# A mixed recurrence and attention kernel: the transfers of Q to the scratch and back are begun by ScalarE instead of SyncE

## The chip, the core and the metric

The kernel runs on one core of a Trainium2 chip. The metric is the device time of one execution in microseconds (us), lower being better. Five engines have instruction streams of their own: TensorE (PE, its weight loads shown as PEld), VectorE (DVE), ScalarE (ACT), GpSimd (POOL) and SyncE (SP). They meet only at semaphores. Sixteen DMA engines move the data; a transfer is begun by an instruction of one of the streams.

## The reference, cut to what matters

Eight sequences (B = 8) of 256 tokens by 512 features go through two layers. Sequences do not depend on each other.

```python
# layer 0: token shift, five mixed streams, a recurrence for each head, a gated output, a small FFN
xn = _ln(x, ln1_w, ln1_b);  sx = _token_shift(xn, state[:, i1])
x5 = xn[:, :, None] + sx[:, :, None] * (maa_stack + xxx)
w  = jnp.exp(-jnp.exp(time_decay + jnp.tanh(x5[:, :, 1] @ decay_w1) @ decay_w2))
r, k, v = ...Wr, ...Wk, ...Wv;   g = jax.nn.silu(x5[:, :, 4] @ Wg.T)
def step(s, rkvw):                      # 32 heads of 16 x 16 state
    a = k_t[:, :, :, None] * v_t[:, :, None, :]
    out = jnp.einsum('bhk,bhkd->bhd', r_t, u * a + s)
    return (a + w_t[:, :, :, None] * s, out)
x = x + att * g @ Wo.T;   ...;   x = x + rr * (kk @ ffn_Wv.T)
# layer 1: attention of 32 query heads over 8 key heads of the context, head size 16
q = hidden_state @ Wq + bq;  k, v = context @ Wk + bk, context @ Wv + bv
attn = jax.nn.softmax(q k^T * scale + mask);   out = attn v @ Wo + bo
x = layernorm(out + hidden_state) * gamma + beta
```

## The kernel before, in words

The loop `for b in range(B)` treats one sequence a turn, as a software pipeline over three. In `loop(b, a, n)` of each engine the recurrence of sequence b is finished, the attention of the sequence before (a = b - 1) runs, and the projections of the next one (n = b + 1) are made. In `tail(b, a, n, m)` follow the output projection and the FFN of b, the key, value and query projections of b, and the first steps of sequence n's recurrence. The order on each engine is written out by hand; PE's small jobs within a loop stand in the table `PIECES`, the attention's ticks in `TICKS`.

The recurrence is cut into 16 units a sequence (`UNITS`). Unit u works in a buffer of `AB`, of which there are four (`NAB`), and goes through these hands:

- SP loads the values of the unit, broadcast from the DRAM scratch `v_scratch` (`unit_in`, L224). It may do so once PE has reduced unit u - 4 (semaphore `red`).
- ACT copies the initial state into the buffer (`initial`, L596, semaphore `begin`), once the load has landed.
- The product with k is made by DVE (L838) or, for units 8 to 14 of sequences 1 to 7 (`POOLED`), by POOL (L478).
- DVE runs the scan over the tokens (`recurrence`, four instructions at L860), then multiplies by r (`times_r`, L873), for which it waits for `begin`.
- PE sums the heads (`reduce`, L1245).

`K0` = 5: the tail of turn b - 1 treats units 0 to 4 of sequence b, the loop of turn b units 5 to 15. So unit 5 is the first of a turn, and unit 8, the fourth, is the first whose product is POOL's and comes with the first tick of the attention (`FIRST` = 3).

Q has to change its layout between its projection and the scores. ACT scales it from PSUM (L701) and rounds it to a high part in `kT` (L704, semaphore `q_hi`); DVE makes the low part in `rT` (L1069, `q_lo`). Both parts go out to the DRAM scratch `q_scratch` and are read back into `Q4` (named Q in the rows), 16 partitions at a time: `queries_out` has 2 x 4 transfers of 128 KB (L323), `queries_in` 2 x 4 of 256 KB (L334), of which the first four wait until the high part has landed in the scratch, the last four for the low part. PE's first scores of a turn wait for `q4_in`.

All transfers of the kernel before are begun by SP, in the order of its stream, on one queue. At the end of a turn stand `queries_out(b)`, `queries_in(b)` and `freed("Wq", b)`; then the next turn begins with `x_again`, `prev_of`, `freed("WvT", n)`, the load of unit 8 (`following`) and `values_out(n)` (L278). `freed(w, b)` loads into the ring of four weight slots what comes next there, once PE is through with weight w: for `"Wq"` that is the load of WgT for the sequence after next (in most turns), for `"WvT"` the load of WoT.

On ACT the last instructions of a turn are L701, L704 and `initial(n, 5)`, the copy for unit 5; the next turn begins with the copy of the values projection (L563), which waits for PE and for DVE's use of the old values.

Of the kernel before, what the change touches and what calls it, by code (L numbers as in the profile page):

```python
# [5 lines left out]
F32 = mybir.dt.float32  # L6
# [6 lines left out]
H, HS = 32, 16  # L13
# [11 lines left out]
AUNITS = TT * KVH  # L25
# [31 lines left out]
for _b in range(B):  # L57
# [18 lines left out]
    sc_ps=2 * AUNITS, neg_low=AUNITS, neg=AUNITS, pr=AUNITS, pt_ps=AUNITS, pt=AUNITS, pv=AUNITS, ot=SETS, ot_ps=SETS, at=SETS,  # L76
# [4 lines left out]
def build(nc, d):  # L81

    ctx = ExitStack()
    with ctx:
        def sb(name, shape, dt=F32):
            return ctx.enter_context(nc.sbuf_tensor(name, shape, dt))
# [28 lines left out]
        kT, rT, wT, g = ([sb(f"{n}{i}", [P, C, T]) for i in range(2)] for n in ("kT", "rT", "wT", "g"))  # L115
# [9 lines left out]
        Q4 = sb("Q4", [P, H // 2, T], F32R)  # L125
# [15 lines left out]
        qscr = nc.dram_tensor("q_scratch", (2, 2 * HS, H // 2, T), F32, kind="Internal").ap()  # L141
        wvscr = nc.dram_tensor("wv_scratch", (P, C, E), F32, kind="Internal").ap()

        sem = {n: ctx.enter_context(nc.semaphore("s_" + n)) for n in PER}
# [14 lines left out]
        def count(name, b, k):  # L159

            return b * PER[name] + k

        def past(name, b, k):

            return b >= 0 and count(name, b, k) > 0
# [24 lines left out]
        def _(sp):  # L190
# [16 lines left out]
            def freed(name, b):  # L207

                i = USES.index((name, b)) + NW
                if i < len(USES):  # L210
                    weight_in(*USES[i])
# [102 lines left out]
                        at_ = h2 * 64 + part * 16  # L314
                        sp.dma_start(K4[at_:at_ + 16, h2, :, :].bitcast(F32), kscr[part % 2]).then_inc(sem["k4_in"], 16)

            def queries_out(b):
                for part, (signal, src) in enumerate((("q_hi", kT[b % 2]), ("q_lo", rT[b % 2]))):
                    if past("q4_in", b - 1, 128):
                        sp.wait_ge(sem["q4_in"], count("q4_in", b - 1, 128))  # L320
                    sp.wait_ge(sem[signal], count(signal, b, 1))
                    for l in range(4):
                        sp.dma_start(qscr[part].rearrange("r (c l) t -> l r c t", l=4)[l],  # L323
                                     src[l * 32:l * 32 + 32, :, :]).then_inc(sem[signal + "_out"], 16)

            def queries_in(b):
                for part, out in enumerate(("q_hi_out", "q_lo_out")):
                    sp.wait_ge(sem[out], count(out, b, 64))
                    if past("sc_ps", b - 1, 2 * AUNITS):
                        sp.wait_ge(sem["sc_ps"], count("sc_ps", b - 1, 2 * AUNITS))  # L330
                    for h2 in range(2):
                        for again in range(2):
                            at_ = h2 * 64 + part * 32 + again * 16
                            sp.dma_start(Q4[at_:at_ + 16, :, :].bitcast(F32),  # L334
                                         qscr[part, h2 * HS:h2 * HS + HS]).then_inc(sem["q4_in"], 16)

            def result_out(a):
                sp.wait_ge(sem["y_done"], count("y_done", a, 1))
                sp.dma_start(d["out"][a], at[:]).then_inc(sem["y_out"], 16)
# [34 lines left out]
            for b in range(B):  # L374
                a, n, m = b - 1, b + 1 if b + 1 < B else None, b + 2 if b + 2 < B else None
                x_again(b)
                if m is not None:
                    prev_of(m)
                for i in range(STEPS):
                    if n is not None:  # L380
                        if i == 0:
                            freed("WvT", n)
                        if i == 1:
                            values_out(n)
                            freed("WkT", n)
                        if i == 5:
                            freed("WrT", n)
                    if i == 8:
                        context_in(b, n)
                    if i == 3 and b >= 2:  # L390
                        result_out(b - 2)
                    following(b, K0 + i)
                if n is not None:
                    freed("WgT", n)
                    following(n, 0)
                if b > 0:
                    mask_in(b)
                if m is not None:
                    state_of(m)
                keys_out(b)  # L400
                keys_in(b)
                if n is not None:
                    following(n, 1)
                freed("WoT", b)
                if m is not None:
                    x_of(m)
                if a >= 0:
                    freed("Wo1", a)
                freed("fWkT", b)
                if n is not None:  # L410
                    following(n, 2)
                freed("fWrT", b)
                if n is not None:
                    following(n, 3)
                freed("fWvT", b)
                if n is not None:
                    following(n, 4)
                queries_out(b)
                queries_in(b)
                freed("Wq", b)  # L420
            result_out(B - 2)
            result_out(B - 1)
# [100 lines left out]
        def _(act):  # L523
# [92 lines left out]
            def turned(a, j):  # L616
# [7 lines left out]
                if 0 <= j - 2 < AUNITS and (j - 2) % 4 == 3:  # L624
# [3 lines left out]
                        act.wait_ge(sem["ot_ps"], count("ot_ps", a, (j - 2) // 4))  # L628
                    sc.copy(OT[:], ps[:, 5, :]).then_inc(sem["ot"], 1)

            def loop(b, a, n):
                for i in range(STEPS):
                    u = K0 + i
                    ticks = TICKS[i] if a is not None else []
                    for j in ticks[0:1]:
                        exps(a, j)
                        turned(a, j)
                    for j in ticks[1:2]:
                        exps(a, j)
                    if n is not None:  # L640
                        for name in PIECES[i]:
                            piece(n, name)
                    if i == STEPS - 1:
                        sc.activation(spare[:], eps_gn[:], ACT.Sqrt)
                    for j in ticks[1:2]:
                        turned(a, j)
                    next_initial(b, u)
                    for j in ticks[2:]:
                        exps(a, j)
                        turned(a, j)  # L650
                act.wait_ge(sem["scan"], count("scan", b, UNITS))
                for q in range(NQ):
                    act.wait_ge(sem["att"], count("att", b, q + 1))
                    ins = sc.activation(kT[b % 2][:, q, :], att_fm[:, q, :], ACT.Square)
                ins.then_inc(sem["sq"], 1)

            def tail(b, a, n, m):
# [44 lines left out]
                                        scale=QSCALE)  # L702
                st.then(ins)
                sc.copy(kT[b % 2][:].bitcast(F32R), wT[b % 2][:]).then_inc(sem["q_hi"], 1)  # L704
                if n is not None:
                    initial(n, 5)

# [798 lines left out]
```

## Time and profile before

| | |
|---|---|
| time, median of 3 runs (lowest to highest) | 1567.72 us (1563.62 to 1571.6) |
| profiled execution: its own time / its span | 1569.68 us / 1567.5 us |
| busy PE / DVE / ACT / POOL | 1239.7 (79%) / 1163.6 (74%) / 580.3 (37%) / 269.9 (17%) us |
| transfers of queue 1 | 214.98 MB, 56.2% of the engines' time |
| the chain that ended last: DMA / SP's queue | 15% / 5% |

The span runs from the first to the last instruction of the profiled execution. Busy time is summed over the span; an engine may well be 74% busy and still wait at the one place in a turn that sets the pace. The chain of waits follows the work back from its last instruction and names what released each step. A turn of the steady state takes some 178 us.

### The profile page before, as it was taken

To read this page: it belongs to the slowest core of one execution; us is meant where nothing else is said; L and a number is where in the kernel's file an instruction comes from. 1 tells how busy PE (TensorE), PEld (TensorE's weight loads), DVE (VectorE), ACT (ScalarE), POOL (GpSimd) and SP (SyncE) were. 2 spreads that over 40 slices of the span, in tenths; PEclk is the share of its full clock that TensorE was granted. 3 is DMA by queue.
4 is the path that set the end of the run, shared out by engine and by line. 5 is a ranking of instruction groups with operands and counts; after the bars stand their busy time and mean duration, and the time that the engine had idled before them with its cause. 6 is when DMAs were issued, how large, how long until landed. Compare 5 with 4: busy or idle time off the path is not lost.

```text
span 1567.5 us, 17736 instructions
## 1 busy us (share of the span) xinstructions
PE 1239.7 (79%) x6144; PEld 815.3 (52%) x6144; DVE 1163.6 (74%) x2488; ACT 580.3 (37%) x1198; POOL 269.9 (17%) x152
## 2 busy tenths in 40 slices
PE   6657689778978799688988799788987894569365
PEld 5535447455655557454665557554564543345242
DVE  4579978578867879678878889578877877584243
ACT  1201211473226611473226621463116620472073
POOL 3111002230123111230122111230113100220000
PEclk9879789899988999999988999799998997699689
DMA  7635578627593477726593477726693467524500
GB/s 286 157 68 175 128 152 137 208 68 142 166 213 105 110 182 130 229 64 132 173 214 109 115 171 139 225 64 129 181 192 130 105 154 144 148 48 114 76 18 14
DMA packets 59193, 216.11 MB, mean 138 GB/s; under 512 B 9312, under 2 KB 23904, under 8 KB 46560
## 3 DMA queue, kind: packets, MB, share of 16 engines
q1 hardware_dynamic: 59104, 214.98, 56.2%
q8 instruction: 49, 0.80, 0.2%
q14 instruction: 40, 0.33, 0.1%
HBM read 195.03 MB, written 19.92 MB: 137 GB/s over the span
## 4 chain that ended last, share of the span: by engine, by line
PE 33%; DVE 19%; issue 18%; DMA 15%; SPq 5%; ACT 5%; POOL 5%; POOLq 0%; DVEq 0%
DMA AB<-v_scratch 11%; PE ps L1119 11%; PE ps L1126 8%; DVE AB L860 7%; PE ps L1276 4%; DMA x_in_t<-in_x 3%; PE ps L1302 3%; POOL AB L478 3%; DVE SM L914 2%; DVE AB L873 2%; ACT PT L623 2%; SPq L323 2%; PE ps L1161 1%; PE ps L1245 1%; POOL X L469 1%
## 5 line engine op out<-in xcount | busy, mean ns | idle before, releaser
L860 DVE TENSOR_TENSOR_SCAN AB<-wT,s,AB 128x255 f32<-128x255 f32 x512 | 361.4, 767 | 80.1 <-POOL AB L478 78.1
L914 DVE CUSTOM_DVE_ANT_0 SM<-ps,mask_t 128x256 f32<-128x256 f32 x512 | 185.2, 419 | 124.9 <-PE ps L1263 124.6
L1119 PE MATMUL ps<-X,ring 128*128 128x256 f32 x1024 | 256.9, 411 | 6.0 <-POOL X L469 6.0
L1119 PEld LDWEIGHTS ps<-X,ring 128*128 128x128 f32 x1024 | 209.2, 208 | 56.6 <-issue 17.7
L612 ACT ACTIVATE SM<-SM,nmax 128x256 f32<-128x256 f32 x512 | 217.6, 498 | 51.3 <-DVE nmax L914 51.1
L1276 PE MATMUL ps<-ident,SM 128*128 128x128 f32 x1024 | 152.5, 297 | 96.4 <-ACT PT L623 62.3
L1276 PEld LDWEIGHTS ps<-ident,SM 128*128 128x128 f32 x1024 | 124.6, 153 | 150.6 <-ACT SM L612 84.1
L1126 PE MATMUL ps<-ring,SM 128*128 128x512 f32 x384 | 182.9, 630 | 19.5 <-DVE SM L991 18.3
L469 POOL TENSOR_TENSOR X<-X,xnT_t 128x1024 f32<-128x1024 f32 x40 | 97.3, 2432 | 451.4 <-DVE X L802 451.4
L478 POOL TENSOR_TENSOR AB<-AB,kT 128x1020 f32<-128x1020 f32 x49 | 115.6, 2359 | 338.4 <-DVE AB L873 170.6
L1263 PE MATMUL ps<-K,Q 128*128 128x512 f32 x256 | 113.6, 512 | 68.7 <-issue 50.0
L873 DVE TENSOR_TENSOR AB<-AB,rT 128x1024 f32<-128x1024 f32 x128 | 156.3, 1221 | 9.9 <-ACT AB L596 5.5
L623 ACT COPY PT<-ps 128x1024 f32<-128x1024 f32 x128 | 128.0, 1000 | 29.2 <-PE ps L1276 29.2
L1119 PE MATMUL ps<-SM,ring 128*128 128x256 f32 x512 | 120.7, 396 | 20.2 <-DVE SM L1059 12.6
L1245 PE MATMUL ps<-AB,pick 128*32 128x256 f32 x1024 | 86.2, 418 | 62.9 <-DVE att_fm L881 33.2
L1126 PEld LDWEIGHTS ps<-ring,SM 128*128 128x128 f32 x384 | 75.2, 200 | 109.5 <-issue 108.2
L1119 PEld LDWEIGHTS ps<-SM,ring 128*128 128x128 f32 x512 | 100.5, 199 | 43.2 <-issue 28.9
L458 POOL TENSOR_TENSOR rs<-ve,half 128x1 f32<-128x1 f32 (+1 forms) x40 | 32.6, 815 | 484.7 <-DVE ve L1018 266.6
L838 DVE TENSOR_TENSOR AB<-AB,kT 128x1020 f32<-128x1020 f32 x79 | 94.4, 1196 | 11.7 <-DMA AB<-v_scratch 11.7
L1263 PEld LDWEIGHTS ps<-K,Q 128*128 128x128 f32 x256 | 47.9, 217 | 91.4 <-issue 53.5
L1245 PEld LDWEIGHTS ps<-AB,pick 128*32 128x32 f32 x1024 | 23.1, 112 | 114.1 <-issue 75.2
L1161 PE MATMUL ps<-th_t,mw 128*128 128x256 f32 x320 | 79.3, 391 | 3.0 <-DVE X L802 1.3
(119 smaller groups left out, 1302.1 us busy)
## 6 DMA issues: line engine op xcount, KB each, us to landing
AB<-v_scratch SPq DMA_DIRECT2D x128, 512.0 KB
Q<-q_scratch SPq DMA_DIRECT2D x64, 256.0 KB, 10.7
x_in_t<-in_x SPq DMA_DIRECT2D x16, 512.0 KB, 16.1
ring<-in_WkT SPq DMA_DIRECT2D x8, 1024.0 KB, 10.6
ring<-in_WrT SPq DMA_DIRECT2D x8, 1024.0 KB, 10.4
ring<-in_WgT SPq DMA_DIRECT2D x8, 1024.0 KB, 18.2
ring<-in_WoT SPq DMA_DIRECT2D x8, 1024.0 KB, 21.5
ring<-in_fWkT SPq DMA_DIRECT2D x8, 1024.0 KB, 4.9
```

The costliest lines, as they stand in the source:

```text
L469: gp.tensor_tensor(x5[:], x5[:], xnT[:, :, 1:T + 1], ALU.add).then_inc(sem["x5"], 1)
L478: gp.tensor_tensor(ab, ab, kT[b % 2][:, c:c + 1, 0:T - 1].to_broadcast([P, DH, T - 1]), ALU.mult).then_inc(sem["kvp"], 1)
L612: ins = sc.activation(SM[:, (j + 1) % 2, h, :], SM[:, (j + 1) % 2, h, :], ACT.Exp, scale=-1.0, bias=nmax[:, j % 2, h:h + 1])
L623: sc.copy(PT[(j - 1) % NPT][:], fm["B"]).then_inc(sem["pt"], 1)
L860: ins = vv.tensor_tensor_scan(state, wT[b % 2][:, c, 0:T - 1], state, s0[:, b % 2, c, q * DH + k:q * DH + k + 1], ALU.mult, ALU.add)
L873: vv.tensor_tensor(state, state, rT[b % 2][:, c:c + 1, :].to_broadcast([P, DH, T]), ALU.mult).then_inc(sem["y"], 1)
L914: ins = vv.tensor_tensor_reduce(out=SM[:, (j + 1) % 2, h, :], in0=sps, in1=mask[:, j // KVH, :], scale=-1.0, scalar=3.0e38, op0=ALU.add, o ...
L1119: ins = mm(out[:, c, :], w[:, k, c * P:(c + 1) * P], x[:, k, :], start=(k == 0), stop=(k == C - 1))
L1126: ins = mm(out[:, i, :], x[:, k, i * P:(i + 1) * P], w[:, k, :], start=(k == 0), stop=(k == C - 1))
L1245: ins = mm(ps[j * H:(j + 1) * H, 4, 0:T], pick[:, c, 0:H], AB[:, (b * UNITS + u) % NAB, j, :], start=(c == 0), stop=(c == C - 1))
L1263: mm(tm["A"][:, h, :], Q4[:, 2 * kv + h, qt * P:(qt + 1) * P], K4[:, :, kv, :], start=True, stop=True).then_inc(sem["sc_ps"], 1)
L1276: ins = nc.tensor.transpose(tm["B"][:, t, h * P:(h + 1) * P], SM[:, j % 2, h, t * P:(t + 1) * P], ident[:])
```

## The change

`queries_out` and `queries_in` are written into ACT's stream with the same waits, transfers and semaphores, and called there between the rounding of Q (L704) and `initial(n, 5)`. They are gone from SP's. The transfers then go through ACT's own queue; everything else stays on SP's.

```diff
@@ block.sync
-            def queries_out(b): ...
-            def queries_in(b): ...
@@
                 if n is not None:
                     following(n, 4)
-                queries_out(b)
-                queries_in(b)
                 freed("Wq", b)
@@ block.scalar
+            def queries_out(b):
+                for part, (signal, src) in enumerate((("q_hi", kT[b % 2]), ("q_lo", rT[b % 2]))):
+                    if past("q4_in", b - 1, 128):
+                        act.wait_ge(sem["q4_in"], count("q4_in", b - 1, 128))
+                    act.wait_ge(sem[signal], count(signal, b, 1))
+                    for l in range(4):
+                        act.dma_start(qscr[part].rearrange("r (c l) t -> l r c t", l=4)[l],
+                                     src[l * 32:l * 32 + 32, :, :]).then_inc(sem[signal + "_out"], 16)
+
+            def queries_in(b):
+                for part, out in enumerate(("q_hi_out", "q_lo_out")):
+                    act.wait_ge(sem[out], count(out, b, 64))
+                    if past("sc_ps", b - 1, 2 * AUNITS):
+                        act.wait_ge(sem["sc_ps"], count("sc_ps", b - 1, 2 * AUNITS))
+                    for h2 in range(2):
+                        for again in range(2):
+                            at_ = h2 * 64 + part * 32 + again * 16
+                            act.dma_start(Q4[at_:at_ + 16, :, :].bitcast(F32),
+                                         qscr[part, h2 * HS:h2 * HS + HS]).then_inc(sem["q4_in"], 16)
@@ tail of block.scalar
                 sc.copy(kT[b % 2][:].bitcast(F32R), wT[b % 2][:]).then_inc(sem["q_hi"], 1)
+                queries_out(b)
+                queries_in(b)
                 if n is not None:
                     initial(n, 5)
```

SP's stream at the end of a turn and the beginning of the next, before:

```order
L205 DMA ring<-in_WrT 128x2048
L224 DMA AB<-v_scratch 128x1x1024
L323 DMA q_scratch<-kT 128x1x256 x4
L323 DMA q_scratch<-rT 128x1x256 x4
L334 DMA Q<-q_scratch 16x4096 x8
L205 DMA ring<-in_WgT 128x2048
L251 DMA x_in_t<-in_x 128x1024
L259 DMA prev<-in_prev 128x8
L205 DMA ring<-in_WoT 128x2048
L224 DMA AB<-v_scratch 128x1x1024
```

And the same place now:

```order
L205 DMA ring<-in_WrT 128x2048
L224 DMA AB<-v_scratch 128x1x1024
L205 DMA ring<-in_WgT 128x2048
L251 DMA x_in_t<-in_x 128x1024
L259 DMA prev<-in_prev 128x8
L205 DMA ring<-in_WoT 128x2048
L224 DMA AB<-v_scratch 128x1x1024
```

The 16 transfers of Q are gone from between the load of unit 7 and that of WgT; the last row is the load of unit 8.

ACT's stream at the same place, before (the first L596 is the copy for unit 4, the next for unit 5, the last for unit 6):

```order
L596 COPY AB<-s 128x4
L701 ACTIVATE wT<-ps,bq 128x256 x4
L704 CAST kT<-wT 128x1024
L596 COPY AB<-s 128x4
L563 COPY vT<-ps 128x4x256
L596 COPY AB<-s 128x4
```

And now (the line numbers of ACT's stream are 22 lower ahead of the moved functions and 2 lower behind them):

```order
L574 COPY AB<-s 128x4
L699 ACTIVATE wT<-ps,bq 128x256 x4
L702 CAST kT<-wT 128x1024
L615 DMA q_scratch<-kT 128x1x256 x4
L615 DMA q_scratch<-rT 128x1x256 x4
L626 DMA Q<-q_scratch 16x4096 x8
L574 COPY AB<-s 128x4
L541 COPY vT<-ps 128x4x256
L574 COPY AB<-s 128x4
```

The 16 transfers stand ahead of the copy for unit 5, and so do their waits: for DVE's low part, and for both parts to land in the scratch. In the last turn nothing stands behind them but the exponentials of the last attention.

## Rows read from the trace of the kernel before

**Rows 1.** The page: shares of the chain that ended last, by line.
```profile
DMA AB<-v_scratch 11%; PE ps L1119 11%; PE ps L1126 8%; DVE AB L860 7%; PE ps L1276 4%; DMA x_in_t<-in_x 3%; PE ps L1302 3%; POOL AB L478 3%; DVE SM L914 2%; DVE AB L873 2%; ACT PT L623 2%; SPq L323 2%; PE ps L1161 1%; PE ps L1245 1%; POOL X L469 1%
```

**Rows 2.** Waits, whole span: who for whom, us in total, times, longest.
```profile
DVE AB L860 <- POOL AB L478: 78.1, 16, 11.3
...
SPq L321 <- ACT kT L704: 107.2, 7, 28.0
```

**Rows 3.** Timeline of DVE: start us, us, instruction, [idle before <- released by].
```profile
289.06 1.39 DVE L860 TENSOR_TENSOR_SCAN AB<-wT,s,AB 128x255 f32<-128x255 f32 x2 [10.03 <-POOL AB L478]
...
611.11 1.22 DVE L873 TENSOR_TENSOR AB<-AB,rT 128x1024 f32<-128x1024 f32 x1
...
645.99 2.67 DVE L860 TENSOR_TENSOR_SCAN AB<-wT,s,AB 128x255 f32<-128x255 f32 x4 [11.35 <-POOL AB L478]
...
653.39 2.67 DVE L860 TENSOR_TENSOR_SCAN AB<-wT,s,AB 128x255 f32<-128x255 f32 x4 [0.30 <-POOL AB L478]
```

**Rows 4.** Timeline of POOL: the products of units 8 and 9.
```profile
643.61 2.35 POOL L478 TENSOR_TENSOR AB<-AB,kT 128x1020 f32<-128x1020 f32 x1 [12.13 <-DMA AB<-v_scratch]
650.99 2.36 POOL L478 TENSOR_TENSOR AB<-AB,kT 128x1020 f32<-128x1020 f32 x1 [5.04 <-DMA AB<-v_scratch]
```

**Rows 5.** Timeline of SP's queue, 606 to 654 us.
```profile
606.31 2.58 SPq L323 DMA_DIRECT2D q_scratch<-kT  x4
...
611.56 3.78 SPq L334 DMA_DIRECT2D Q<-q_scratch  x8
615.39 0.42 SPq L205 DMA_DIRECT2D ring<-in_WgT  x1
...
616.80 0.43 SPq L205 DMA_DIRECT2D ring<-in_WoT  x1
617.27 0.63 SPq L224 DMA_DIRECT2D AB<-v_scratch  x1
618.02 13.07 SPq L278 DMA_DIRECT2D v_scratch<-vT  x4
...
631.62 4.50 SPq L224 DMA_DIRECT2D AB<-v_scratch  x2
```

**Rows 6.** DMA in stretches of 4 us: engines' busy time, clock, DMA share, GB/s.
```profile
604.00:608.00 4.00, 4.00 (x20) 3.54 (x19) 2.36 (x4) 2.30 (x6) 0.00 (x0) 1.00 0.10 24
...
616.00:620.00 4.00, 4.00 (x28) 3.20 (x21) 4.00 (x6) 0.00 (x0) 0.00 (x0) 1.00 0.97 115
...
632.00:636.00 4.00, 3.18 (x18) 2.02 (x19) 2.64 (x16) 0.39 (x1) 0.00 (x0) 1.00 1.03 421
...
644.00:648.00 4.00, 2.59 (x10) 2.10 (x10) 2.01 (x4) 4.00 (x10) 1.95 (x1) 0.50 0.49 143
```

**Rows 7.** Landing of L323's transfers (first) and L334's, 600 to 660 us.
```profile
DMA to landing us min/median/max: 2.4/2.5/2.5
...
DMA to landing us min/median/max: 4.7/10.5/16.3
```

**Rows 8.** Timeline of ACT, 603 to 616 us.
```profile
603.59 1.57 ACT L701 ACTIVATE wT<-ps,bq 128x256 f32<-128x256 f32 x4 [11.08 <-issue]
605.19 1.04 ACT L704 CAST kT<-wT 128x1024 fp32r<-128x1024 f32 x1
606.14 0.19 ACT L596 COPY AB<-s 128x4 f32<-128x4 f32 x1
614.66 1.01 ACT L563 COPY vT<-ps 128x1024 f32<-128x1024 f32 x1 [8.33 <-PE ps L1119]
```

**Rows 9.** Timeline of PE: spreading of stream W, then the reductions of units 4 and 5.
```profile
613.70 1.89 PE L1161 MATMUL ps<-th_t,mw 128*128 128x256 f32 x8
615.52 1.07 PE L1245 MATMUL ps<-AB,pick 128*32 128x256 f32 x16
```

**Rows 10.** The last boundary between turns: SP's queue, then DVE.
```profile
1324.81 4.28 SPq L224 DMA_DIRECT2D AB<-v_scratch  x3
...
1340.45 0.42 DVE L914 CUSTOM_DVE_ANT_0 SM<-ps,mask_t 128x256 f32<-128x256 f32 x1 [9.22 <-PE ps L1263]
...
1350.15 2.67 DVE L860 TENSOR_TENSOR_SCAN AB<-wT,s,AB 128x255 f32<-128x255 f32 x4 [6.57 <-POOL AB L478]
```

More of the change, by code:

```diff
@@ L315, in keys_in @@
                         sp.dma_start(K4[at_:at_ + 16, h2, :, :].bitcast(F32), kscr[part % 2]).then_inc(sem["k4_in"], 16)
[L317 to L335, printed above, removed]
             def result_out(a):
```

## Prediction, made before the changed kernel ran

> **What bounds the kernel now.** I read the page's chain of waits first. Beside PE's matmuls, its largest line is a transfer, the unit loads AB<-v_scratch, with 11% of the span [rows 1]. The table of waits then says who pays: DVE's scans waited 78.1 us for POOL's products, in 16 waits of up to 11.3 us [rows 2]. Where these are, DVE's timeline shows: one long wait a turn, before the scan of unit 8, from 10.03 us at 289 us to 11.35 us at 645.99 us [rows 3]. Six of the seven boundaries between turns have one of 10.0 to 11.4 us, the last has 6.57 us [rows 10]. POOL in turn had waited 12.13 us for the load of that unit, landed at 643.6 us [rows 4]. So at this place DMA sets the pace.
>
> Why it lands so late stands in SP's queue and in the DMA stretches. SP could not begin the load of WgT at 603.5 us, when PE had done with Wq (ACT's L701, which waits for the same matmuls, started at 603.59 [rows 8]), since the 16 transfers of Q stood ahead. Between turns SP waited 107.2 us at L321 for ACT's rounded Q, in 7 waits [rows 2]. At 606.31 it began the writes, at 611.56 the reads, and came to WgT at 615.39; the load of unit 8 went out at 617.27 [rows 5] and landed 26.3 us later. Meanwhile the DMA engines did next to nothing from 604 to 608 us (share 0.10), then were full while the reads of Q came through at only 115 GB/s (share 0.97), where the weights behind them went at 421 GB/s [rows 6]. The 2.10 MB of Q reads at 115 GB/s are 18.2 us of all sixteen engines, and the last of them, issued at 614.9, landed 16.3 us later, at 631.2 [rows 5, 7]. In one queue WgT, x, WoT and unit 8 come behind that.
>
> **What leaves SP.** 16 issues, 606.31 to 615.34, 9.0 us with their waits [rows 5], and the wait for `q_hi`. WgT (1.05 MB) and x (0.52 MB) are then issued at about 603.7 instead of 615.4. At 421 GB/s they are 3.7 us of engine time, and it falls into the idle stretch before 608 us. WoT then waits for PE's projection of the values, done at 613.7 (PE's next instruction begins there [rows 9]), and unit 8 for the reduction of unit 4.
>
> **What comes to ACT.** The same 16 issues, 8 at 0.64 us (2.58 / 4, with the gaps) and 8 at 0.47 (3.78 / 8) [rows 5], with two waits for landings of 2.4 to 2.5 us [rows 7]. ACT has rounded Q at 606.2 [rows 8]; on SP the sequence took until 615.3, so ACT is free at about 615.5. No row shows an issue by ACT. From below it costs what SP's does, as the same queue hardware would; from above I allow 1.0 us each (the dearest issue of SP that waits for nothing is 0.63 us [rows 5], so this is half as much again), and ACT is free at about 622. I take SP's price, the nearest row. The writes meet x's load for about a microsecond (x is 0.52 MB / 421 GB/s = 1.2 us); that may push their landing by as much, and I leave it in the range.
>
> What stands behind these issues on ACT is the copy for unit 5 (606.14 before) and then L563, which was not due before 614.66 [rows 8]. DVE's L873 of unit 5 waits for that copy. It ran at 611.11 [rows 3]; now it can run at 615.5 + 0.2 = 615.7, so DVE stands still for 4.6 us. PE's spread for stream W at 613.70 [rows 9] hangs on the DVE instruction behind (L802), so PE, POOL and the issue of unit 8 move by the same 4.6 us, the last to about 621.5.
>
> **What covers the 4.6 us.** DVE's own wait of 11.35 us before unit 8. DVE was ready for that scan at 645.99 - 11.35 = 634.64 and now is at 639.2. Without any stall of the load the turn gains at most 11.35 - 4.6 = 6.7 us.
>
> **When unit 8 lands.** Bounds from both sides. If all transfers share the engines with no overlap at all, only the 3.7 us moved into the idle stretch count: landing at 643.6 - 3.7 = 639.9, product until 642.3, gain 3.7 us. If unit 8 passes the slow reads of Q (which leave most of the engines' rate unused: 115 of 421 GB/s), it lands before 637 and the product is ready when DVE is: gain 6.7 us. I take 637.5, since WoT can go between the Q reads and unit 8 right behind them: the scan at 639.9, gain 6.1 us. Then comes unit 9. Its load was issued at 631.62, after 13.07 us in which SP's writes of v_scratch had been held up in the full queue [rows 5], and landed at 650.9 [rows 4]. With 3.7 us of work done early and part of the reads of Q overlapped I take 646; its scan follows at 646 + 2.4 = 648.4 at the earliest against 653.39 [rows 3]. So a turn gains about 5.0 us, within 3.7 and 6.7.
>
> The Trainium skill, page "DMA: Bandwidth & Descriptors", section "Queues, rings and completion order", says that each DMA engine takes turns between the queues it has work for, a packet at a time. By that, unit 8 and WoT need not wait behind Q, which is the higher bound above.
>
> **Q itself.** It landed at 631.2, DVE's L914 now comes at 631.8 + 4.6 = 636.4. So Q may land 5 us later than before and cost nothing. Even with WoT's 2.5 us (1.05 MB at 421 GB/s) taken from it, it lands at 633.7.
>
> **The last boundary** (1310 to 1350 us). Nothing is projected for a next sequence, and the loads of units 8 to 10 went out together at 1324.81 only since SP was held by Q [rows 10]. They will go out early. But there DVE waited 9.22 us for the scores, thus for Q, until 1340.45 and then 6.57 us for the product of unit 8 [rows 10]. The second wait goes. The first grows, because the early loads (fWrT, x and unit 8, 2.10 MB, 5.0 us at 421 GB/s) run beside the writes of Q: by 0 to 5 us, of which I take 4. That leaves 2.5 us. In turn 7 nothing is behind Q on either engine: 0.
>
> **The sum.** 6 boundaries x 5.0 + 2.5 = 32.5 us. Against the profiled execution's own 1569.68 that is 1537.2. The median of the runs shown is 1.96 us lower, so 1567.72 - 32.5 = 1535 us. PE's clock, at 0.50 after the wait and 1.00 before it [rows 6], may be low for less long; I count nothing for it.
>
> **Rivals.** A, no overlap (chance 0.17): engines as busy as at 616 us (share 0.97) gain nothing from a second queue, so only the early 3.7 us count: 6 x 3.7 + 1 = 23 us, 1545. Against it: the bytes per second at that share are a quarter of what other transfers reach. The skill's same page, section "Issuing engines are not separate DMA queues", speaks for A: transfers begun by different engines run on the same DMA engines, and spreading them saves issue time only. The trace cannot decide it, having one data queue.
>
> B, the hold of ACT eats the gain (0.10): with issues at about 0.9 us, or writes that land late beside x, ACT is free at 620 to 622 and DVE's new stall is about as long as the old wait: within 5 us of before, 1567.
>
> C, slower (0.14): the hold passes the cover. It decides at the point where DVE is ready for unit 8 later than 645.99, thus when ACT is free after 615.5 + 6.7 = 622.2 us; that needs 16 issues at 1.0 us or landings of 6 us each instead of 2.5. At 1.3 us an issue, 16 x (1.3 - 0.57) = 12 us more hold, each of the six boundaries loses 12 - 6.7 = 5 us: 1567.7 + 6 x 5 = 1598 (7 us more if the last boundary also loses). For it: no row shows ACT issuing. Against it: 7 us of margin.
>
> D, more than forecast (0.10): the full 6.7 us at six boundaries, 5 at the last, and 5 or more from PE's clock: 1567.7 - 50 = 1518.
>
> **The numbers.** Forecast 0.49 (its own range 1527 to 1544), A 0.17, B 0.10, C 0.14, D 0.10. A difference under about 0.5% (7.8 us) can't be told from none. Faster: 0.49 + 0.17 + 0.10 = 0.76. Same: B and a small part of C, 0.12. Slower: 0.12. The range, 1520 to 1574, leaves out most of C and part of D.
>
> **What would show it.** DMA share between 604 and 608 us of a turn near 0.8 instead of 0.10; WgT issued some 12 us before ACT's last Q transfer; on ACT the copy for unit 5 some 9.3 us behind L702; a new wait of DVE for ACT before L873 of unit 5, 4.6 us long at seven boundaries; the wait before unit 8's scan down from 10-11 us to 0 to 3; POOL's product for unit 9 starting some 5 us earlier in the turn; two queues with data, of which ACT's has 25 MB (8 x 3.1). The prediction is wrong in its core if the new wait of DVE is over 10 us, if the load of unit 8 still takes over 20 us to land, or if DVE's wait moves to L914, thus to Q.

## The result and the profile after

| | before | after |
|---|---|---|
| time, median of 9 runs each | 1570.44 us | 1558.36 us |
| lowest to highest | 1563.62 to 1577.86 | 1552.58 to 1562.75 |
| ratio, 95% interval | | 0.9913 (0.9886 to 0.9939) |
| profiled execution: own time / span | 1569.68 / 1567.5 us | 1562.75 / 1560.6 us |

The change makes the kernel faster, by 0.9%, some 12 to 14 us. The forecast was 32.5 us: the sign was right, the size more than twice too large. The profiled execution of the changed kernel is the slowest of its nine, so the two profiled executions differ by only 6.9 us.

The page of the changed kernel, its queues and the shares of its chain by line:

```profile
q1 hardware_dynamic: 47840, 189.80, 47.8%
q10 hardware_dynamic: 11264, 25.17, 9.6%
...
PE ps L1119 12%; DVE AB L860 7%; PE ps L1126 7%; PE ps L1276 5%; DMA x_in_t<-in_x 4%; DMA AB<-v_scratch 3%; PE ps L1302 3%; PE ps L1161 3%; PE ps L1245 3%; DVE SM L914 2%; ACT PT L601 2%; DVE AB L873 2%; POOL AB L456 2%; ACTq L615 2%; ACTq L626 1%
```

The transfers of Q are on a queue of their own, and the unit loads' share of the chain fell from 11% [rows 1] to 3%. ACT's issues, which were on no chain before, are on it now. The table of waits, DVE's rows (us in total, times, longest):

```profile
DVE AB L873 <- ACT AB L574: 47.2, 16, 5.9
...
DVE AB L860 <- POOL AB L456: 21.1, 13, 3.5
```

DVE's wait for POOL's products fell from 78.1 to 21.1 us [rows 2]: 57 us of waiting went, but 47 us of a wait for ACT came, 35 us of it in the seven waits for the copy for unit 5. Where the rest is, the turn from 603 us shows, the one of [rows 3 to 9]. ACT's timeline, then SP's queue, then the landings of L615's transfers and of L626's:

```profile
603.01 2.55 ACTq L615 DMA_DIRECT2D q_scratch<-kT  x4
605.66 3.10 ACTq L615 DMA_DIRECT2D q_scratch<-rT  x4
609.92 3.62 ACTq L626 DMA_DIRECT2D Q<-q_scratch  x8
613.59 0.20 ACT L574 COPY AB<-s 128x4 f32<-128x4 f32 x1 [10.66 <-issue]
```

```profile
600.22 0.32 SPq L205 DMA_DIRECT2D ring<-in_WgT  x1
...
610.58 0.33 SPq L205 DMA_DIRECT2D ring<-in_WoT  x1
621.08 0.59 SPq L224 DMA_DIRECT2D AB<-v_scratch  x1
621.79 2.05 SPq L278 DMA_DIRECT2D v_scratch<-vT  x4
```

```profile
DMA to landing us min/median/max: 2.9/3.4/5.0
...
DMA to landing us min/median/max: 4.3/15.8/20.9
```

WgT is issued ahead of Q, as forecast. An issue by ACT costs about what SP's does (2.55 us for four writes and 3.62 for eight reads, against 2.58 and 3.78 [rows 5]; the second four writes took 3.10 on ACT). The copy for unit 5 ran 10.6 us behind the start of the writes, where the forecast had 9.3: the writes took up to 5.0 us to land, 2.5 before [rows 7]. Q's last transfer landed at 634 us, 31 us into the turn against 25 before. Unit 8's load was issued at 621.08, 18.1 us into the turn where it was 11.0 before.

What followed on PE and on DVE, with the stretches of 4 us around it (busy time of PE, PEld, DVE, ACT and POOL, then the granted clock, DMA share, GB/s):

```profile
616.23 3.78 PE L1161 MATMUL ps<-th_t,mw 128*128 128x256 f32 x8 [5.68 <-DVE X L802]
619.94 1.94 PE L1245 MATMUL ps<-AB,pick 128*32 128x256 f32 x16
```

```profile
601.00:605.00 4.00, 4.00 (x21) 3.52 (x20) 2.36 (x4) 1.89 (x4) 0.00 (x0) 1.00 0.91 323
...
613.00:617.00 4.00, 0.77 (x2) 0.68 (x3) 3.18 (x3) 0.20 (x1) 0.75 (x1) 0.80 0.81 158
617.00:621.00 4.00, 4.00 (x20) 2.44 (x22) 3.90 (x7) 1.11 (x2) 1.43 (x1) 0.50 1.09 190
```

```profile
613.82 1.22 DVE L873 TENSOR_TENSOR AB<-AB,rT 128x1024 f32<-128x1024 f32 x1 [5.94 <-ACT AB L574]
...
633.45 1.23 DVE L802 TENSOR_TENSOR X<-ps,sx_t 128x1024 f32<-128x1024 f32 x1 [1.86 <-PE ps L1161]
...
641.43 2.67 DVE L860 TENSOR_TENSOR_SCAN AB<-wT,s,AB 128x255 f32<-128x255 f32 x4 [1.35 <-POOL AB L456]
```

DVE stood still for 5.94 us behind ACT's copy, PE for 5.68 us behind DVE. Then PE's clock was granted at 0.50 (1.2 GHz) where it had been 1.00 (2.4 GHz): the spread of stream W took 3.78 us instead of 1.89 and the reductions 1.94 instead of 1.07 [rows 9]. PE had no idle time left in this stretch, so these 2.8 us came on top of the stall: DVE reached its first L914 8.75 us later in the turn than before (34.3 us after the making of Q's low part against 25.5). The wait before unit 8's scan fell from 11.35 us [rows 3] to 1.35, but the scan began only 1.2 us earlier in the turn (38.5 against 39.7).

At unit 9 even that was gone: its scan came 47.3 us into the turn, against 47.1 before. PE's rows, then POOL's, then DVE's:

```profile
640.13 4.99 PE L1119 MATMUL ps<-X,ring 128*128 128x256 f32 x16
644.96 1.04 PE L1276 MATMUL ps<-ident,SM 128*128 128x128 f32 x8
```

```profile
645.97 2.37 POOL L456 TENSOR_TENSOR AB<-AB,kT 128x1020 f32<-128x1020 f32 x1 [4.57 <-DMA AB<-v_scratch]
```

```profile
646.27 0.42 DVE L914 CUSTOM_DVE_ANT_0 SM<-ps,mask_t 128x256 f32<-128x256 f32 x1 [0.83 <-PE ps L1263]
...
648.53 0.42 DVE L914 CUSTOM_DVE_ANT_0 SM<-ps,mask_t 128x256 f32<-128x256 f32 x1 [0.80 <-PE ps L1263]
...
650.25 2.66 DVE L860 TENSOR_TENSOR_SCAN AB<-wT,s,AB 128x255 f32<-128x255 f32 x4
```

POOL had the product of unit 9 ready at 648.3, and DVE did not wait for it. DVE had waited twice for PE's scores instead, and the first of them stood on PE behind the matmuls of L1119. Before, PE had done those matmuls while DVE waited for unit 8, in 3.72 us from 634.33; now they ran from 640.13, in 4.99 us.

Counted from the making of Q's low part (L1069), for the first six boundaries of each profiled execution, means of times in DVE's timeline, in us:

| kernel | L873 of unit 5 | first L914 (wait before) | scan of unit 8 (wait before) | scan of unit 9 | scan of unit 11 |
|---|---|---|---|---|---|
| before | 4.8 | 25.9 (0.3) | 39.4 (10.5) | 46.8 | 67.3 |
| after | 10.0 | 32.8 (0.0) | 37.7 (1.8) | 46.5 | 65.6 |
| e1 | 4.8 | 31.5 (6.0) | 37.6 (3.0) | 45.3 | 64.3 |
| e2 | 4.8 | 26.2 (0.7) | 36.1 (6.9) | 43.6 | 64.2 |
| e3 | 7.4 | 28.9 (0.0) | 39.5 (7.6) | 47.0 | 67.5 |
| e4 | 4.8 | 29.3 (3.8) | 34.5 (2.1) | 45.0 | 62.2 |
| e5 | 9.9 | 32.2 (1.6) | 38.5 (3.3) | 45.8 | 66.4 |
| e6 | 4.8 | 26.7 (1.2) | 33.9 (4.1) | 44.2 | 61.1 |
| e7 | 4.8 | 25.7 (0.1) | 35.5 (6.7) | 46.1 | 63.6 |
| e8 | 5.7 | 26.4 (0.0) | 39.2 (9.8) | 46.8 | 67.0 |
| e9 | 4.8 | 26.0 (0.5) | 33.3 (4.2) | 40.3 | 60.4 |
| e10 | 4.8 | 27.6 (2.2) | 34.3 (3.6) | 41.3 | 61.0 |
| e11 | 9.9 | 33.8 (0.0) | 36.9 (0.0) | 47.1 | 66.2 |
| e12 | 10.0 | 30.7 (0.0) | 34.0 (0.4) | 45.0 | 62.7 |

At units 8 and 11 a boundary gains 1.7 us in the mean, at unit 9 only 0.3. Seven times 1.7 would be the 12 us between the medians, but that agreement is luck: in these two executions the seven turns from one L1069 to the next, added up, gained 5.5 us. Some of the 1.7 us is lost again later in the turn; where, stays open.

### The profile page after: what moved, and what is told of

It reads as the page before. It is cut to its first block, busy times and chain, and to the rows that moved or that the text cites. A ratio compares the mean times of both kernels' runs of the same rounds, so it can differ in the third digit from the quotient of the medians.

```text
span 1560.6 us, 17736 instructions
## 1 busy us (share of the span) xinstructions
PE 1238.3 (79%) x6144; PEld 814.7 (52%) x6144; DVE 1165.3 (75%) x2488; ACT 581.5 (37%) x1198; POOL 270.1 (17%) x152
## 4 chain that ended last, share of the span: by engine, by line
PE 37%; DVE 20%; issue 19%; DMA 9%; ACT 6%; POOL 4%; ACTq 3%; SPq 1%; POOLq 0%; DVEq 0%
PE ps L1119 12%; DVE AB L860 7%; PE ps L1126 7%; PE ps L1276 5%; DMA x_in_t<-in_x 4%; DMA AB<-v_scratch 3%; PE ps L1302 3%; PE ps L1161 3%; PE ps L1245 3%; DVE SM L914 2%; ACT PT L601 2%; DVE AB L873 2%; POOL AB L456 2%; ACTq L615 2%; ACTq L626 1%
## 5 line engine op out<-in xcount | busy, mean ns | idle before, releaser
L860 DVE TENSOR_TENSOR_SCAN AB<-wT,s,AB 128x255 f32<-128x255 f32 x512 | 362.1, 768 | 23.2 <-POOL AB L456 21.1
L914 DVE CUSTOM_DVE_ANT_0 SM<-ps,mask_t 128x256 f32<-128x256 f32 x512 | 185.3, 419 | 124.7 <-PE ps L1263 124.3
L1119 PE MATMUL ps<-X,ring 128*128 128x256 f32 x1024 | 250.8, 404 | 6.0 <-POOL X L447 6.0
L1119 PEld LDWEIGHTS ps<-X,ring 128*128 128x128 f32 x1024 | 205.1, 204 | 54.4 <-issue 17.6
L1276 PE MATMUL ps<-ident,SM 128*128 128x128 f32 x1024 | 148.6, 293 | 64.3 <-ACT PT L601 62.2
L873 DVE TENSOR_TENSOR AB<-AB,rT 128x1024 f32<-128x1024 f32 x128 | 156.1, 1220 | 50.5 <-ACT AB L574 47.2
L1263 PE MATMUL ps<-K,Q 128*128 128x512 f32 x256 | 108.8, 494 | 60.3 <-issue 36.8
L1245 PE MATMUL ps<-AB,pick 128*32 128x256 f32 x1024 | 89.6, 433 | 70.2 <-DVE att_fm L881 41.0
L601 ACT COPY PT<-ps 128x1024 f32<-128x1024 f32 x128 | 128.0, 1000 | 34.5 <-PE ps L1276 34.5
L1119 PE MATMUL ps<-SM,ring 128*128 128x256 f32 x512 | 119.3, 393 | 19.6 <-DVE SM L1059 12.0
L1119 PEld LDWEIGHTS ps<-SM,ring 128*128 128x128 f32 x512 | 99.8, 197 | 41.9 <-issue 28.1
L1161 PE MATMUL ps<-th_t,mw 128*128 128x256 f32 x320 | 89.9, 430 | 31.7 <-DVE X L802 30.0
L1161 PEld LDWEIGHTS ps<-th_t,mw 128*128 128x128 f32 x320 | 65.9, 213 | 51.6 <-DVE X L802 32.8
## 6 DMA issues: line engine op xcount, KB each, us to landing
ring<-in_WkT SPq DMA_DIRECT2D x8, 1024.0 KB, 10.5
ring<-in_WrT SPq DMA_DIRECT2D x8, 1024.0 KB, 10.6
```

The lines of the kernel that those rows point to most:

```text
L601: sc.copy(PT[(j - 1) % NPT][:], fm["B"]).then_inc(sem["pt"], 1)
L860: ins = vv.tensor_tensor_scan(state, wT[b % 2][:, c, 0:T - 1], state, s0[:, b % 2, c, q * DH + k:q * DH + k + 1], ALU.mult, ALU.add)
L873: vv.tensor_tensor(state, state, rT[b % 2][:, c:c + 1, :].to_broadcast([P, DH, T]), ALU.mult).then_inc(sem["y"], 1)
L914: ins = vv.tensor_tensor_reduce(out=SM[:, (j + 1) % 2, h, :], in0=sps, in1=mask[:, j // KVH, :], scale=-1.0, scalar=3.0e38, op0=ALU.add, o ...
L1119: ins = mm(out[:, c, :], w[:, k, c * P:(c + 1) * P], x[:, k, :], start=(k == 0), stop=(k == C - 1))
L1161: ins = mm(fm["C"][:, c, :], mw2[:, SLOT[s], c * P:(c + 1) * P], th[:, STREAM[s][0], :], start=True, stop=True)
```

## The experiments

Each was timed in rounds with the kernel before. First series, before 1569.8 us.

**e1_copy_first**: the changed kernel with ACT's copy ahead of the transfers.

```diff
+                if n is not None:
+                    initial(n, 5)
                 queries_out(b)
                 queries_in(b)
-                if n is not None:
-                    initial(n, 5)
```

> The changed kernel, with ACT's copy for unit 5 put ahead of the 16 transfers of Q instead of behind them; ACT is held as long as before, but nobody waits for it in that time. Theory T1 (the hold of ACT ate the gain: DVE stood 4.7 to 5.9 us before L873 of unit 5, PE idled 5.7 us behind it and then ran at half clock): the stall is gone, L1161 takes 1.9 us again and not 3.8, and each of the seven boundaries gains 3 to 5 us: about 1540 us, 1.0 to 1.5% under the changed kernel. Rival R1 (the load of unit 8 still lands too late, since Q's reads and the loads share the DMA engines): DVE's stall is gone but its wait for unit 8 is 6 to 9 us again, and the time stays at 1558 us within 4.

Measured: 1546.0 us, ratio 0.9853 (0.9822 to 0.9884). The stall before L873 is gone, and 9 us of time with it, 0.6% where T1 had expected 1.0 to 1.5%; so the hold did eat part of the gain. R1 was wrong: the wait for unit 8 was 3.0 us in the mean, not 6 to 9. What neither had named took the rest: a wait of DVE for the scores, thus for Q, stood in the stall's place, 3.4 to 9.5 us at these boundaries. DVE's timeline in the same turn:

```profile
635.86 0.42 DVE L914 CUSTOM_DVE_ANT_0 SM<-ps,mask_t 128x256 f32<-128x256 f32 x1 [9.22 <-PE ps L1263]
...
640.31 2.67 DVE L860 TENSOR_TENSOR_SCAN AB<-wT,s,AB 128x255 f32<-128x255 f32 x4 [1.31 <-POOL AB L456]
```

In that turn Q took up to 23.8 us to land, against 16.3 before [rows 7].

**e2_loads_first**: the kernel before, one queue, WgT, x and prev ahead of Q.

```diff
+                freed("Wq", b)
+                if b + 1 < B:
+                    x_again(b + 1)
+                    if b + 3 < B:
+                        prev_of(b + 3)
                 queries_out(b)
                 queries_in(b)
-                freed("Wq", b)
```

(At the beginning of a turn `x_again` and `prev_of` are then left for the first turn alone.)

> The kernel before (all transfers on SP's queue), with the loads of WgT, x and prev begun ahead of the transfers of Q. ACT is not held and there is no second queue. T1 and R1 both expect the 3.7 us of engine time that falls into the idle stretch, at six or seven boundaries: 1570 - 24 = 1546 us. Rival R2 (PE's own work sets the pace behind unit 8, so that an earlier unit 8 brings little): 1.5 us a boundary or less, 1560 us or more.

Measured: 1543.83 us, 0.9829 (0.981 to 0.9849), as expected to 2 us. The early loads are worth 3.3 us a boundary at unit 8, all that the second queue had been credited with in rival A. R2 is out. Moving three loads ahead of Q in SP's stream gives twice what the change gives.

**e3_hold_only**: the kernel before, with the hold of ACT alone.

```diff
+                if n is not None:
+                    act.wait_ge(sem["q_lo_out"], count("q_lo_out", b, 64))
                 if n is not None:
                     initial(n, 5)
```

> The kernel before (all transfers on SP's queue), with one wait added: ACT waits for the landing of the low part of Q in the scratch before its copy for unit 5. So it has the hold of the changed kernel, some 7 to 8 us, and nothing else of it. T1: DVE stalls by some 3 us before L873 of unit 5, and its wait of 11 us for unit 8 covers that, together with PE's slower matmuls: no change, 0 to 5 us slower. R2 (PE's own work sets the pace): PE's shift comes through, 3 us or more at each boundary, 1590 us or more.

Measured: 1571.72 us, 1.001 (0.9994 to 1.0026). DVE's timeline:

```profile
613.00 1.23 DVE L875 TENSOR_TENSOR AB<-AB,rT 128x1024 f32<-128x1024 f32 x1 [2.47 <-ACT AB L596]
...
645.00 2.67 DVE L862 TENSOR_TENSOR_SCAN AB<-wT,s,AB 128x255 f32<-128x255 f32 x4 [6.68 <-POOL AB L478]
```

A stall of 2.5 us, grown to 4.1 us at the first L914 of this turn behind PE's slower spread (L1163, 3.50 us), is paid by the wait for unit 8, which fell to 6.68 us. The hold costs nothing as long as the load is late; once the load is early it costs time, 9 us in e1. It had been priced against the old wait, which the same change was to remove.

**e4_unit8_first**: e1, and the load of unit 8 ahead of WoT.

```diff
-                        if i == 0:
-                            freed("WvT", n)
...
                     following(b, K0 + i)
+                    if i == 0 and n is not None:
+                        freed("WvT", n)
```

> The copy for unit 5 ahead of Q's transfers, as in e1, and besides the load of unit 8 ahead of that of WoT on SP's queue. T1: nothing of the wait for unit 8 is left, 6 to 8 us a boundary, about 1522 us. R1: this is the first kernel in which unit 8 lands in time, so the gain over e1 is large, 4 us or more a boundary. R2: no more than 1.5 us a boundary against the kernel before, 1558 us.

Measured: 1533.87 us, 0.9752 (0.9729 to 0.9775): 12 us under e1, or 1.7 us a boundary, where R1 had said 4 or more and T1 1522 us. DVE's rows show why: Q's landing still held DVE 3.8 us and unit 9 came late behind the weights.

Second series, before 1568.26 us. By then three things were known to end at almost the same time in the changed kernel: DVE behind the hold, unit 8 and Q.

**e5_pe_busy**: the changed kernel, PE kept busy in its idle time.

```diff
                 if name == "spW":
+                    if n >= 2:
+                        pe.wait_ge(sem["q_hi"], count("q_hi", n - 2, 1))
+                        for _ in range(9):
+                            mm(ps[0:H, 2, 0:T], pick[:, 0, 0:H], mw2[:, 0, 0:T], start=True, stop=True)
                     pe.wait_ge(sem["x5m"], count("x5m", n, 2))
```

> The changed kernel, with nine matmuls into a free stretch of PSUM put ahead of PE's wait for the spread of stream W, at six boundaries. They fill about 4.3 of the 4.4 to 5.7 us that PE stands idle behind DVE's stall, and nothing reads them. Theory T2 (part of the lost gain is PE's clock: after the idle stretch the spread took 3.8 us instead of 1.9 and the reductions 1.9 instead of 1.1): the spread takes 1.9 us again, DVE is ready for unit 8 2 to 3 us earlier, and what comes of it is 1 to 2.5 us a boundary: 1545 to 1552 us. Rival R3 (the clock's loss is covered, the landing of unit 8 or of Q ends last anyway): the spread is fast, the time stays at 1558 us within 3.

Measured: 1551.1 us, 0.9883 (0.9858 to 0.9909). Against the changed kernel's 0.9913 that is 0.3% with overlapping intervals: not decided by the time. The median lies in T2's range (1545 to 1552) and below R3's (1558 within 3), so R3 can't be called right. The trace is that of the slowest of the six executions (1557.21 us). In it the spread took 1.99 us again, and in four of six turns DVE was at its first L914 after 30.2 to 30.9 us instead of 31.8 to 34.3; but there the wait for unit 8 grew to 3.2 to 4.2 us, and in the other two Q held DVE 4.4 and 4.8 us. So the mechanism of R3, the landings covering what the clock gives, is seen in that execution, and which theory has the time stays open here.

**e6_sp_unit8**: e2 and e4's second edit, on one queue.

> All transfers on SP's queue, WgT, x and prev ahead of Q's, and besides the load of unit 8 ahead of that of WoT. In the kernel with the early loads alone DVE still waited 6.9 us for unit 8, behind 1.05 MB of WoT. If that wait is the queue's order alone, it falls by the 2.5 us of WoT at each boundary: 1543.8 - 17 = 1527 us. If unit 8 lands late for another reason, or unit 9 then takes over, 1540 us.

Measured: 1532.15 us, 0.9751 (0.9727 to 0.9776). The wait for unit 8 fell by 2.7 us, as the queue's order said, but 3.1 us then stood before unit 9, so the time lies between the two expected, 1527 and 1540. The same time as e4, without ACT or a second queue.

**e7_after_q**: e4, with SP waiting for Q.

```diff
+                    if i == 0 and b > 0:
+                        sp.wait_ge(sem["q4_in"], count("q4_in", b - 1, 128))
                     following(b, K0 + i)
```

> The kernel with the copy for unit 5 and the load of unit 8 first, with SP waiting for Q's landing before it begins the load of unit 8 and all behind it, so that Q's reads share the DMA engines with nothing. Theory T3 (reads of Q that share the engines land later, and so the scores of a turn): DVE's wait of 4.4 us before its first L914 of a turn goes, Q lands 25 us behind the making of its low part instead of 29 to 34, unit 8 lands at about 29 us; 2 us or more a boundary are gained: about 1520 us. Rival: sharing costs Q nothing that matters, and holding the loads back by 15 us costs as much as it gives: 1534 us within 4, or slower, since the ring of weights and unit 9 come late.

Measured: 1547.75 us, 0.9864 (0.9845 to 0.9884). T3's mechanism is borne out: with nothing beside it the last read of Q landed after 15.4 us in the turn from 594 us and after 16.5 us at most in the whole execution (e4: 20.1), and DVE's wait before its first L914 fell from 3.8 to 0.1 us. Its time was wrong, and the rival's "or slower" right: unit 8, begun only then, had DVE wait 6.7 us. In this kernel the earlier Q costs more, in a later unit 8, than it gives.

**e8_writes_only**: the eight writes begun by ACT, the eight reads by SP.

```diff
 (in SP's stream)
                 if n is not None:
                     following(n, 4)
+                queries_in(b)
                 freed("Wq", b)
 (in ACT's stream)
                 queries_out(b)
-                queries_in(b)
```

> Half of the change: ACT begins the eight writes of Q to the scratch, SP the eight reads back, at their old place ahead of WgT. ACT is held only until the last write is issued, some 5.8 us, so DVE stalls about 1 us, covered by its wait for unit 8. WgT and x come as late as in the kernel before. T1: no change, 1570 us within 4. If writing from a second queue were itself worth something, 5 us or more faster.

Measured: 1565.88 us, 0.9988 (0.9973 to 1.0003): no change, as expected. DVE stood still for 0.5 us, once for 2.0. With the reads still ahead of WgT on SP's queue, moving the writes alone gives nothing; moving the reads alone was not tried.

Third series, before 1568.09 us.

**e9_sp_units**: e2, and units 8 to 10 ahead of WoT and Wo.

```diff
-                        if i == 0:
-                            freed("WvT", n)
-                        if i == 1:
-                            values_out(n)
-                            freed("WkT", n)
...
                     following(b, K0 + i)
+                    if i == 1 and n is not None:
+                        values_out(n)
+                    if i == 2 and n is not None:
+                        freed("WvT", n)
+                        freed("WkT", n)
```

> All transfers on SP's queue; WgT, x and prev ahead of Q's, then the loads of units 8, 9 and 10 ahead of WoT and Wo, which are not used before the tail. In the kernel that put only unit 8 first, the scan of unit 9 came 10 us behind that of unit 8, where 7 us is the work between them. If unit 9's load waits only for the weights ahead of it (2.1 MB, 5 us), 2 to 3 us a boundary come back against that kernel: about 1515 us. If units 9 and 10 are bound by their own transfers or by PE, 1530 us.

Measured: 1525.55 us, 0.9723 (0.9698 to 0.9748). Unit 9 now comes 7.1 us behind unit 8 and 3.9 us earlier in the turn than in e6; but at unit 11 only 0.7 us of that is left. So the median is 6.6 us under e6's, not the expected 17 or so, and the intervals of the two overlap.

**e10_act_units**: the same order of loads, with Q begun by ACT as in e1.

> The same order of SP's loads, with the transfers of Q begun by ACT behind its copy for unit 5. If a second queue is worth something once nothing is held by it, this is faster than the same order on one queue, by the 2 us or so by which unit 8 can pass Q. Rival (two queues only trade Q's landing for unit 8's): within 4 us of the one-queue kernel or slower, with a wait of DVE for Q of 3 us or more at each boundary.

Measured: 1524.44 us, 0.9727 (0.9702 to 0.9752). No difference from one queue, as the rival said, though its wait for Q was shorter than it had said: 2.2 us in the mean, not 3 or more. Neither hope for unit 8 came true. POOL's product of unit 8 began 31.9 us behind L1069 in the mean, in e9 30.9: on two queues unit 8 did not pass Q, and Q's scores came 1.6 us later as well. DVE's wait for unit 8 is shorter than in e9 only because DVE itself comes later (in e9 it was 4.91 us, for Q 0.85, in the same turn):

```profile
618.25 0.42 DVE L914 CUSTOM_DVE_ANT_0 SM<-ps,mask_t 128x256 f32<-128x256 f32 x1 [3.02 <-PE ps L1263]
...
624.81 1.39 DVE L860 TENSOR_TENSOR_SCAN AB<-wT,s,AB 128x255 f32<-128x255 f32 x2 [3.43 <-POOL AB L456]
```

**e11_held_unit8** and **e12_held_busy8**: the changed kernel with unit 8 ahead of WoT (e4's second edit), without and with the nine matmuls of e5.

> The changed kernel as it is (ACT held before the copy for unit 5), with the load of unit 8 ahead of WoT. If what is left of the lost gain is the landing of unit 8, its wait of 1.4 to 3.5 us goes: 1558 - 12 = 1546 us. If DVE's readiness behind the hold binds (at 37 us of the turn), less than 1 us a boundary: 1553 us or more.

> As the last, with the nine matmuls that keep PE's clock up ahead of the spread of stream W. With the landing of unit 8 out of the way, PE's clock can show: theory T2 says 1.5 to 2.5 us a boundary against the kernel without these matmuls, about 1535 us. If Q's landing then ends last (DVE's wait before its first L914 of a turn 3 us or more), no difference.

Measured: 1562.88 us, 0.9964 (0.9948 to 0.998), and 1535.02 us, 0.9784 (0.9759 to 0.9808). PE's timeline of each, first without, then with the added matmuls (L1186 there; the profile has two records for each):

```profile
617.90 3.64 PE L1161 MATMUL ps<-th_t,mw 128*128 128x256 f32 x8 [5.77 <-DVE X L802]
```

```profile
601.88 4.07 PE L1186 MATMUL ps<-mw,pick 128*32 128x256 f32 x18
606.25 1.99 PE L1161 MATMUL ps<-th_t,mw 128*128 128x256 f32 x8 [0.30 <-DVE X L802]
```

With unit 8 in time, DVE's readiness binds, as the second theory of e11 said (0.8 us at unit 8, 1553 us or more), and nine matmuls that compute nothing are worth 28 us. T2's mechanism is there: the spread is fast again. But the 28 us are not the clock's alone, and T2's 1.5 to 2.5 us at six boundaries would be 9 to 15; that it named the time, 1535, is partly luck. DVE's timeline in e11 shows a second cause, and with it why e11 is 0.5% slower than the changed kernel, which neither theory had named:

```profile
637.44 2.37 DVE L828 TENSOR_TENSOR s<-s,mean 128x64 f32<-128x64 f32 x1
...
642.76 2.67 DVE L860 TENSOR_TENSOR_SCAN AB<-wT,s,AB 128x255 f32<-128x255 f32 x4
...
648.90 0.42 DVE L914 CUSTOM_DVE_ANT_0 SM<-ps,mask_t 128x256 f32<-128x256 f32 x1 [2.14 <-PE ps L1263]
```

L828, a small instruction right ahead of the first L914, takes 0.22 to 0.23 us in every other kernel. In e11 it took 2.32 to 2.37 us at five of the six boundaries. At these five POOL's product of unit 8, now early, had just begun (here it ran from 637.38 to 639.72) and L828 ended with it; at the sixth L828 began first and took 0.22 us. So e11's earlier unit 8 cost DVE 2.1 us, PE then idled 4.4 to 4.5 us for DVE instead of up to 2.5, and DVE waited 2.1 to 2.6 us for the scores of the next tick (1.9 at the sixth boundary): unit 8 gained 0.8 us and unit 9 lost 0.6. In e12 DVE is through L828 before that product begins. How the 28 us divide between the clock and this was not measured; at the first L914 they are 3.2 us a boundary, of which L828 makes 1.7.

## Why the prediction came out too large

**What held.** The bound was the landing of unit 8 behind Q. WgT and x moved ahead of Q into the idle stretch (DMA share 0.91 where it had been 0.10), and e2 confirms their price: 3.3 us a boundary at unit 8, 3.7 forecast. ACT's issues cost about what SP's do, so rival C's condition did not arise. None of the three signs by which the prediction was to be wrong in its core appeared: the new wait was 5.9 us at most, the load of unit 8 took 17 to 20 us, and DVE did not wait at its first L914 at the first six boundaries. The signs looked at each link, and the error was in how they add up.

**Step "DVE stands still for 4.6 us".** It was 4.5 to 5.9 us, since the writes landed later beside x and WgT (up to 5.0 us instead of 2.5). That was in the range, and is the small part.

**Step "PE, POOL and the issue of unit 8 move by the same 4.6 us".** This failed. DVE's first L914 moved by 6.9 us in the mean and 8.75 in the turn shown, as PE's clock fell behind the idle time that the stall made, at a place where PE had been busy without a gap. I had counted nothing for the clock and had looked only at its possible gain. "At most 6.7 us" should have been 11.35 - 8.75 = 2.6 in that turn, and 10.5 - 6.9 = 3.6 in the mean, of which 1.8 were still waited for unit 8.

**Step "when unit 8 lands".** 637.5 was forecast for a landing that had been 643.6, so 6.1 us of gain; measured 639.0 in a turn that began 3.3 us earlier, so 1.2 us. Its issue moved from 11.0 to 18.1 us of the turn, since the reduction that frees its buffer stands on PE behind the slowed spread. WoT, issued 10.5 us ahead of it, took its share too: in e11, with unit 8 ahead of WoT, the product began 31.9 us behind L1069 in the mean instead of 35.3. I had added the early issue of the weights as a gain and, though I had worked out the issue of unit 8 at 621.5, had subtracted nothing for it. And the term by which unit 8 passes Q on a second queue has nothing behind it: in each pair with the same order of loads its load was issued at the same time, 10 us behind L1069, and POOL's product of it began later on two queues than on one, 35.3 against 33.7 us behind L1069 (e1, e2), 32.1 against 31.6 (e4, e6), 31.9 against 30.9 (e10, e9).

**Step "a turn gains about 5.0 us" (unit 9).** This failed too. The forecast let unit 9's scan follow its load. POOL's product of unit 9 did begin 1.7 us earlier in the mean, not 5, and the scan came 0.3 us earlier: DVE now waited for PE's scores between the two units, behind matmuls that PE had done before in DVE's long wait. That wait had covered PE's work as well, and the sum had no term for it.

**The last boundary.** 2.5 us were forecast; unit 8's scan came 3.6 us earlier there. The stall of 4.8 us was paid by the wait for Q, which fell from 9.22 to 4.69 us where the forecast had it grow.

**Step "Q may land 5 us later and cost nothing".** True only behind DVE's stall. Without it (e1) Q was the next bound, with 6.0 us. So three ends lie within a few us of each other, and lifting one alone brings little against the changed kernel: e1 0.6%, e5 0.3% (not clear of noise), e11 nothing. Lifting two brings 1.6% (e4) and 1.3% (e12).

**Rivals.** A (no gain from a second queue) was right in its mechanism: e10 and e9 do not differ (0.9727 and 0.9723). The page "DMA: Bandwidth & Descriptors" of the Trainium skill, section "Issuing engines are not separate DMA queues", states that transfers begun by different engines run on the same DMA engines and that spreading them saves only the time of issuing; these two runs agree. But A priced only the DMA side. B's time (1567) was the nearest, still 9 us off, and by another way: ACT's issues were as cheap as SP's, and what they held cost more.

**The best version** here is the kernel before with its loads in another order (e9), 2.8% faster and on one queue; e10 equals it.

## What to carry to other kernels

When a change removes a wait and adds a stall, don't let the old wait pay for the stall: it is the wait that goes. Where an engine has no gap in its rows, a stall that makes one can cost its length and the slower clock behind it (here 5.94 and 2.8 us); count both. A long wait of one engine also covers what others do meanwhile: before it goes, look what stood in its shade. And before giving a transfer a second queue, move what can go now ahead of what must wait in the first.

## What the runs showed of the hardware

- Nine matmuls whose result nobody reads, put into 4 to 6 us of PE's idle time, made a kernel 1.8% faster (e11 to e12): the spread behind them took 1.99 us instead of 3.64, and an overlap of DVE and POOL went as well.
- That overlap: a DVE instruction of 0.23 us (L828) took 2.32 to 2.37 us when it began up to 0.2 us behind a POOL product of 2.34 us, five times out of five in e11, and ended with it.
- The reads of Q, 16 partitions each, slow down when other transfers share the engines from another queue: over a whole execution the longest landing was 16.5 us in e7, where SP holds the loads of unit 8 and of WoT back until they have landed, and 22.3 in the changed kernel, 24.1 in e1. In one queue, where WoT and unit 8 come behind them, it was 16.6 to 17.6 (before, e2, e6, e9).
- An issue on ACT's queue took 0.64 to 0.78 us for a write of 128 KB and 0.45 for a read of 256 KB, with the gaps, on SP's 0.62 to 0.65 and 0.47; for ACT's next instruction that time, and the wait for landings between, is lost.
